# A transformer tower's layer input halved by token and turned by DMA transposes

## The edit

The step `x` leaves TensorE. ScalarE writes the high half of `H` by token, VectorE the low half, both into `HRX`, and SyncE issues two DMA transposes for each group and layer, each of 128x512 16-bit elements, that fill `HTX` by feature. `TT` becomes a pair of halves, made by ScalarE and a new VectorE step `t/D`; the scores become three 16-bit passes, 12 matmuls of 128 columns in place of four 32-bit products. The staging of the expert weights is written as steps of the list (load, arrival, high half, low half, store), and SyncE issues its loads and stores in the list's order, behind the first clearing of `xs`. The semaphores of the inverse roots are merged in one that counts.

```diff
         row("gather/G", 4.7, (), ["embed/D"])
-        row("embed/D", .72, ["gather/G"], ["x/P", "z/D"])
-    row("x/P", .45, [("embed.0/D", "o3.0/G")[l]])
-    row("x/A", 1.25, ["x/P"], ["t/P", "v/P", "sc/P"])
-    row("x/D", .74, ["x/A"])
-    row("t/P", 1.35, ["x/D"])
+        row("embed/D", .72, ["gather/G"], ["x/D", "z/D"])
+    row("x/A", .62, [("embed.0/D", "o3.0/G")[l]], ["x/S"])
+    row("x/D", 1.1, ["x/A"])
+    row("x/S", 3.0, ["x/D"], ["t/P", "v/P", "sc/P"])
+    row("t/P", 1.35, ["x/S"])
     row("t/A", .62, ["t/P"], ["sc/P"])
-    row("v/P", 1.35, ["x/D"])
+    row("t/D", .74, ["t/A"])
+    row("v/P", 1.35, ["x/S"])
     row("v/A", .62, ["v/P"], ["z/P"])
-    row("sc/P", .95, ["t/A"])
+    row("sc/P", .68, ["t/D"])
     row("sc/D", .65, ["sc/P"], ["pt/P"])
     row("sexp/A", 1.2, ["sc/D"], ["ri/D"])
...
-    row("o1/G", 1.5, ["oroot/G"], ["x.1/P", "z.1/D"] if l == 0 else [("res./D", NHS)])
+    row("o1/G", 1.5, ["oroot/G"], ["x.1/D", "z.1/D"] if l == 0 else [("res./D", NHS)])
...
 def stage_rows():
-    return [("stage/A", .55, [], [("stage/D", 4)]), ("stage/D", .62, ["stage/A"], [])]
+    rows = []
+    for k in range(3):
+        before = (f"st{k - 1}/D", 1) if k else ("st2/D", 2)
+        rows += [(f"sl{k}/S", .5, [], [before]), (f"arrive{k}/L", 3.0, [f"sl{k}/S"], []),
+                 (f"st{k}/A", .55, [f"arrive{k}/L"], [("keepw/S", 2)]), (f"st{k}/D", .62, [f"st{k}/A"], [])]
+    return rows + [("keepw/S", .5, ["st2/D"], [])]
...
+SHUTS = {f"{n}.{l}/A": f"{n}.{l}" for l in range(2) for n in ("v", "pt", "up0", "up1", "up2", "up3")}
+SHUTS |= {f"{n}.{l}/D": f"{n}.{l}" for l in range(2) for n in ("t", "sc", "z", "y", "dn")}
...
-ONCE = {"gp/A": ("stage/D",), "B0/D": ("stage/D",), "B1/D": ("stage/D",), "ews/S": ("o1.0/G",), "tab0/D": ("rank/D",)}
+ONCE = {"gp/A": ("keepw/S",), "B0/D": ("keepw/S",), "B1/D": ("keepw/S",), "ews/S": ("o1.0/G",), "tab0/D": ("rank/D",)}
...
     def turn_of(at, g):
-        if at[:5] == "stage":
-            return 4.0 * g - 120.0
+        if at[:2] in ("sl", "st") and at[2] in "012" or at[:3] in ("arr", "kee") and at[4] in "wve":
+            return 12.0 * g - 120.0
         return 1e4 + g if at[0] == "e" and "." not in at else PACE * g - rest[at]
...
-            HTF[l], TT[l] = (feat(cut()) for _ in range(2))
+            HRX[l] = cut().bitcast(F16).rearrange("p (j a d) -> p j a d", j=G, a=2)
+            TT[l] = pair(cut(), KB)
             HTX[l], HTY[l] = (pair(cut(), KB) for _ in range(2))
...
+                def turn_x(g, l):
+                    if g:
+                        for name in ("t", "v", "sc"):
+                            sp.wait_ge(*filled(g - 1, f"{name}.{l}"))
+                    sp.wait_ge(xd_made[l], g + 1)
+                    for j in range(G):
+                        sp.dma_start(HTX[l][:, :, :, j * P:(j + 1) * P].rearrange("p a k t -> p (a k) t"),
+                                     HRX[l][:, j].rearrange("p a d -> p (a d)"), transpose=True).then_inc(hx_ready[l], 16)
+
...
-                for n in range(NSTAGE, 3 * NX):
-                    sp.wait_ge(stage_low, n - NSTAGE + 1)
-                    load_expert(sp, n)
-                    if n % 3 == 2:
-                        keep_weights(n // 3 - 1)
-                keep_weights(NX - 1)
                 clear(0)
+                kept = [0]
                 for at, g in ORDER:
-                    if at == "keep_h/S":
+                    if at in ("x.0/S", "x.1/S"):
+                        turn_x(g, int(at[2]))
+                    elif at in ("sl0/S", "sl1/S", "sl2/S"):
+                        n = 3 * g + int(at[2])
+                        if n >= NSTAGE:
+                            sp.wait_ge(s_slo, NSET + n - NSTAGE + 1)
+                            load_expert(sp, n)
+                    elif at == "keepw/S":
+                        keep_weights(g)
+                    elif at == "keep_h/S":
                         keep_h(g)
...
                 def layer(g, n, stem, l, q):
-                    if stem == "x":
-                        pe.wait_ge((h_ready, out_ready[0])[l], g + 1)
-                        turn(g, H[l], n)
-                    elif stem == "t":
-                        pe.wait_ge(hx_ready[l], g + 1)
+                    if stem == "t":
+                        pe.wait_ge(hx_ready[l], 16 * G * (g + 1))
                         vacant(g, n)
                         for m in range(KB):
...
                             js = slice(j * P, (j + 1) * P)
-                            i = products(ps(g, n)[:, js], [(TT[l][:, k, js], HTF[l][:, k, js]) for k in range(KB)])
+                            i = products(ps(g, n)[:, js], [(ta[:, k, js], xa[:, k, js]) for k in range(KB)
+                                                           for ta, xa in passes(both(TT[l]), HX2[l])])
                         done(g, n, i)
...
                     if stem == "x":
-                        past(g - 1, f"t.{l}", f"v.{l}", f"sc.{l}")
-                        act.wait_ge(*filled(g, n))
-                        act.activation(flat(HTF[l]), ps(g, n)[:], ACT.Copy)
-                        take(g, n, flat(HTX[l][:, 0]))
+                        after(hx_ready[l], 16 * G * g)
+                        act.wait_ge((h_ready, out_ready[0])[l], g + 1)
+                        act.activation(HRX[l][:, :, 0], H[l], ACT.Copy).then_inc(xa_made[l], 1)
                     elif stem == "y":
                         past(g - 1, f"up3.{l}")
                         high(g, n, HTY[l][:, 0], yh_ready[l])
                     elif stem == "t":
                         past(g - 1, f"sc.{l}")
-                        take(g, n, flat(TT[l]), scale=IWS)
+                        act.wait_ge(*filled(g, n))
+                        act.activation(flat(TT[l][:, 0]), ps(g, n)[:], ACT.Copy, scale=IWS).then_inc(th_made[l], 1)
...
+                    elif stem == "st" and q is not None:
+                        c = 3 * g + q
+                        act.wait_ge(stage_full[c % NSTAGE], 16 * (c // NSTAGE) + 16)
+                        if g >= NEW:
+                            act.wait_ge(wt_stored[g % NEW], 16 * (g // NEW))
+                        act.activation(expert_half(c, 0), STAGE[c % NSTAGE], ACT.Copy, scale=WS).then_inc(s_shi, 1)
...
-                    pool.tensor_tensor(NORM[at][3][:], NORM[at][2][:], minus_half[:], ALU.pow).then_inc(rstd_ready[at], 1)
+                    scaled[0] += 1
+                    rooted[at, g] = scaled[0]
+                    pool.tensor_tensor(NORM[at][3][:], NORM[at][2][:], minus_half[:], ALU.pow).then_inc(pool_step, 1)
...
-                            pool.wait_ge(*filled(g - 1, "x.1"))
+                            pool.wait_ge(xd_made[1], g)
                             pool.wait_ge(*taken(g - 1, "z.1"))
...
                     if stem == "embed":
-                        past(g - 1, "x.0")
+                        after(xd_made[0], g)
+                        if g:
+                            dve.wait_ge(*taken(g - 1, "z.0"))
                         dve.wait_ge(emb_ready, 16 * G * (g + 1))
                         dve.tensor_tensor(H[0], EMB, posb[:, None, :].to_broadcast([P, G, D]), ALU.add).then_inc(h_ready, 1)
                     elif stem == "x":
-                        dve.wait_ge(*taken(g, n))
-                        dve.tensor_tensor(flat(HTX[l][:, 1]), flat(HTF[l]), flat(HTX[l][:, 0]), ALU.subtract).then_inc(hx_ready[l], 1)
+                        dve.wait_ge(xa_made[l], g + 1)
+                        dve.tensor_tensor(HRX[l][:, :, 1], H[l], HRX[l][:, :, 0], ALU.subtract).then_inc(xd_made[l], 1)
+                    elif stem == "t":
+                        dve.wait_ge(th_made[l], g + 1)
+                        release(g, n, dve.scalar_tensor_tensor(flat(TT[l][:, 1]), ps(g, n)[:], IWS, flat(TT[l][:, 0]), ALU.mult,
+                                                               ALU.subtract))
...
+                    elif stem == "st":
+                        c = 3 * g + q
+                        dve.wait_ge(s_shi, NSET + c + 1)
+                        dve.scalar_tensor_tensor(expert_half(c, 1), STAGE[c % NSTAGE], WS, expert_half(c, 0),
+                                                 ALU.mult, ALU.subtract).then_inc(s_slo, 1)
```

More of the change, by code:

```diff
@@ L29 @@
 PACE = 16.0
-HOP = {"P": 0.30, "A": 0.22, "D": 0.22, "G": 0.25, "S": 0.1}
+HOP = {"P": 0.30, "A": 0.22, "D": 0.22, "G": 0.25, "S": 0.1, "L": 0.1}
 def layer_rows(l):
@@ L179, in stage_rows @@
 def stage_rows():
-    return [("stage/A", .55, [], [("stage/D", 4)]), ("stage/D", .62, ["stage/A"], [])]
+    rows = []
[4 more added lines that the diff above has]
+    return rows + [("keepw/S", .5, ["st2/D"], [])]
 OPENS = {"score/P": ["A0", "A1"], "vs/P": ["B0", "B1"], "decay/P": ["D"], "router/P": ["rl"], "rank/P": ["rk"]}
-OPENS |= {f"{n}.{l}/P": [f"{n}.{l}"] for l in range(2) for n in ("x", "t", "v", "sc", "pt", "z", "y", "up0", "up1", "up2", "up3")}
```

(56 more changed lines are left out.)

## The program it belongs to

```python
h = emb[x] + pos[:Tx][None, :, :]
for l in range(n_layers):
    residual = h
    q = h @ wq[l]; k = h @ wk[l]; v = h @ wv[l]
    wei = jnp.einsum('btd,bsd->bts', q, k) * inv_sqrt_d
    wei = jnp.where(causal[None], wei, neg_inf)
    attn = jax.nn.softmax(wei, axis=-1)
    z = jnp.einsum('bts,bsd->btd', attn, v) @ wo[l]
    h = _layer_norm(residual + z, ga[l], ba[l])
    m = jax.nn.relu(h @ wup[l] + bup[l]) @ wdown[l] + bdown[l]
    h = _layer_norm(h + m, gm[l], bm[l])
h = h + attn_ref(_layernorm(h), ...)
h = h + ffn_ref(_layernorm(h), ...)   # softmax router, top 2 of 8 experts, shared part
```

## Baseline

| | before |
|---|---|
| device time, median of 3 runs | 2287.35 us (2286.7 to 2288.09) |
| the profiled execution's own time | 2284.49 us |
| its span in the trace | 2282.4 us |
| TensorE (PE) busy | 2152.0 us, 94% |
| VectorE (DVE) busy | 1765.2 us, 77% |
| GpSimd (POOL) busy | 1506.6 us, 66% |
| ScalarE (ACT) busy | 1371.3 us, 60% |

### One profiled run, no edit

The page is one execution under the profiler, slowest core; times in us unless marked ns, Lnnn a source line. Parts: engine busy times, 40 slices in busy tenths (PEclk is TensorE's granted clock), DMA queues, the critical chain, the costliest instruction groups (busy, mean ns, idle before and its releaser), DMA issues. The chain is left out here.

```text
span 2282.4 us, 52030 instructions
## 1 busy us (share of the span) xinstructions
PE 2152.0 (94%) x18981; PEld 1894.2 (83%) x18981; DVE 1765.2 (77%) x4217; ACT 1371.3 (60%) x3091; POOL 1506.6 (66%) x1349
## 2 busy tenths in 40 slices
PE   3389999999999999999999999999997999999998
PEld 2278888888888888888888888888786888888887
DVE  3456788888888888888888888889887566665777
ACT  3456676666766666766667766666642455554555
POOL 0277867777767777677777677766412566664776
PEclk9599999999999999999999999999998999999999
DMA  6800011122211123111222111123343655744775
GB/s 178 308 11 10 11 48 66 61 71 87 82 66 61 62 74 103 64 64 61 68 82 89 66 61 61 66 98 126 112 160 132 202 173 172 252 129 112 220 219 185
DMA packets 135867, 243.71 MB, mean 107 GB/s; under 512 B 22848, under 2 KB 63744, under 8 KB 135616
## 3 DMA queue, kind: packets, MB, share of 16 engines
q1 hardware_dynamic: 98736, 157.87, 19.7%
q0 software_dynamic: 32400, 81.06, 12.0%
q10 hardware_dynamic: 4480, 1.46, 0.4%
HBM read 137.55 MB, written 138.15 MB: 121 GB/s over the span
## 5 line engine op out<-in xcount | busy, mean ns | idle before, releaser
L1472 ACT ACTIVATE arena<-bank,bupc 128x256 f32<-128x256 f32 (+1 forms) x1024 | 391.5, 489 | 167.1 <-PE bank L1184 165.2
L1274 PE MATMUL bank<-Wdn,arena 128*128 128x256 f16 x3072 | 369.8, 274 | 1.0 <-DVE arena L1744 1.0
L1184 PE MATMUL bank<-arena,Wup 128*128 128x256 f16 x3072 | 363.0, 273 | 3.8 <-DVE arena L1706 3.8
L1184 PEld LDWEIGHTS bank<-arena,Wup 128*128 128x128 f16 x3072 | 300.0, 98 | 39.2 <-DVE arena L1706 3.1
L1274 PEld LDWEIGHTS bank<-Wdn,arena 128*128 128x128 f16 x3072 | 297.1, 99 | 38.7 <-DVE arena L1744 1.3
L891 PE MATMUL bank<-arena 128*128 128x256 f16 x2760 | 320.3, 273 | 7.6 <-DMA arena<-x_pairs 6.5
L1593 POOL TENSOR_SCALAR arena<-arena,mv_o,rstd_o 128x256 f32<-128x256 f32 x128 | 182.8, 1432 | 210.1 <-issue 200.7
L891 PEld LDWEIGHTS bank<-arena 128*128 128x128 f16 x2760 | 269.0, 98 | 40.8 <-DMA arena<-x_pairs 9.1
L1428 ACT ACTIVATE arena<-bank 128x512 f32<-128x512 f32 (+2 forms) x352 | 196.7, 562 | 101.6 <-PE bank L1184 58.5
L1744 DVE TENSOR_TENSOR arena<-arena 128x512 f16<-128x512 f32 x256 | 185.5, 733 | 49.9 <-ACT arena L1472 48.3
L1654 POOL DMA_INDIRECT xs_by_expert<-arena,cur x128 | 127.5, 996 | 95.0 <-issue 66.7
(11 more groups left out here) (217 smaller groups left out, 4685.6 us busy)
## 6 DMA issues: line engine op xcount, KB each, us to landing
xs_by_expert<-zero SPq DMA_DIRECT2D x32, 2048.0 KB, 7.9
y_by_slot<-arena SPq DMA_DIRECT2D x71, 256.0 KB, 2.3
h_rows<-arena SPq DMA_DIRECT2D x32, 256.0 KB, 2.1
x_pairs<-arena SPq DMA_DIRECT2D x32, 256.0 KB, 2.0
arena<-x_pairs SPq DMA_DIRECT2D x32, 256.0 KB, 4.7
arena<-h_rows SPq DMA_DIRECT2D x32, 256.0 KB, 5.0
out<-arena SPq DMA_DIRECT2D x32, 256.0 KB, 2.8
expert_weights<-arena SPq DMA_DIRECT2D x10, 768.0 KB, 5.1
```

Source lines behind the costliest of these rows:

```text
L1184: i = pe.matmul(dst, lhs, rhs, start=(n == 0), stop=(n == len(pairs) - 1))
L1274: i = pe.matmul(ps(g, n)[:, j * D:(j + 1) * D], xa[:, k, j * P:(j + 1) * P], wa[:, k], start=q + j + k + p == 0, stop=q == 3 and j == G - ...
L1472: i = act.activation(dst[:, m], ps(g, n)[:, m * GT:(m + 1) * GT], ACT.Relu, scale=IWS, bias=bupc[:, l, 2 * q + m:2 * q + m + 1])
```

## A guess before measuring

The prediction took TensorE to bound the kernel where the change acts, busy 1198.25 of 1200 us from 300 to 1500 us. Its sum was 2287 - 45 + 5 - 5 + 10 = 2252 us, with a range of 2215 to 2305 us.

## Measured

Run time went up by 2.5%.

| | before | changed |
|---|---|---|
| device time, median of 4 runs | 2287.02 us | 2341.73 us (2341.1 to 2346.22) |
| profiled execution: its time, its span | 2284.49, 2282.4 us | 2341.12, 2339.4 us |
| TensorE busy | 2152.0 us | 2150.5 us |
| VectorE busy | 1765.2 us | 1878.1 us |
| first / last cast to `cur` in the rank step starts at | 360.1 / 1724.8 us | 352.3 / 1782.3 us |

The ratio to before is 1.0251, with a 95% interval of 1.0225 to 1.0276: 54.7 us slower. The last line places the loss. The first group's ranks come 8 us earlier, the last group's 57.5 us later, and from there to the end of the span both kernels take 557 to 558 us. The loss lies between, where the groups follow one another. In the middle of the tower stage a group took 48.2 us (two casts at 987.27 and 1035.51 us) and takes 51.2 us now (1019.15 and 1070.33 us).

The account below looks back on a forecast made before the run.

Parts of the forecast that it names:

- TensorE bounds the stage, so what leaves it comes off the end: From 300 to 1500 us TensorE is busy 1198.25 of 1200 us; work removed shortens the kernel nearly whole if operands arrive in time.
- 10 us of waits: Allowance in the sum for TensorE idling when clears or slow DMA transposes delay its turned input: 10 us added.
- Four transposes at 0.136 us leave, twelve short matmuls replace eight 32-bit ones, which saves 45 us: TensorE, per group and layer: about 0.7 us saved, over 64 group-layers 45 us (27 to 56).
- The new VectorE step costs 5 us: VectorE gains a step like the 733 ns row, 47 us over the kernel, going from 86% to some 90% busy; cost 5 us.
- Staging returns 5 us: At the start, 60 to 120 us: staging no longer ahead of the first groups may return about 5 us.
- The way to a slower kernel: Clears or slow transposes add 1 to 2 us TensorE idling to most of 64 turns: near 2330 us; slower by over 0.2%, chance 0.18.

## Review

### Why the prediction was wrong

The main cause: in the new order of steps GpSimd's gather of the next group's rows waits 6.2 us in each group for VectorE's embedding sum, because both use one buffer. That closed a loop over TensorE, VectorE and GpSimd of 51.2 us a group, longer than the 48.5 us for which TensorE had work: 26.8 us from a late down product through TensorE's list to the product that VectorE waits for, 4.2 us over VectorE to the embedding sum, 19.3 us of GpSimd from the gather on without a pause, and 0.9 us over VectorE to the next group's late down product. With a second row buffer and nothing else altered the changed kernel took 2256.0 us in place of 2341.7 us; the kernel before, given the same buffer, stayed at 2282.5 us against 2283.5 us.

- **TensorE bounds the stage, so what leaves it comes off the end.** This is the step that failed. It held for the kernel before (1198 of 1200 us busy) and was taken over to the changed one without asking whether the new list keeps it so. The prediction's sum had no term for it; its 10 us of waits were for the DMA transposes. The loop and the lower clock behind each wait cost 85.7 us. A group of the changed kernel takes 3.0 us more: TensorE waits 2.7 us in it, loses 1.4 us at the lower clock, and has 1.0 us less work, which comes to 3.1 us.
- **Four transposes at 0.136 us leave, twelve short matmuls replace eight 32-bit ones, which saves 45 us.** The direction was right and the bounds held. The short matmul was put between 0.061 us and the 0.098 us of a weight load, with 0.9 us for twelve; it measured 0.063 us, 0.75 us for twelve, near the lower bound. By these rows 0.86 us should go per group and layer, 1.7 us a group; with the second row buffer, at full clock, only 1.0 us went. The same 480 products with `Wup` in five groups took 58.9 us in place of 56.5, and those with `Wdn` 58.6 in place of 57.4, together 0.7 us more a group. Over the whole execution TensorE's busy time fell by 40.0 us (2152.0 to 2112.0 us). Why the other products got dearer in the new order was not tested. So the 45 us were near the truth, with two errors that cancel.
- **The new VectorE step costs 5 us.** No cost of it shows: cutting it in the changed kernel from 512 to 16 elements gave 2343.4 us against 2341.7 us. With the second row buffer VectorE was 92% busy and TensorE waited for it hardly at all. How full VectorE is did not decide this case.
- **Staging returns 5 us.** The direction was right; put into the kernel before and nothing else, the new staging returned 11 us.
- **The way to a slower kernel was seen in the DMA transposes, late behind clears and expert loads, with 2330 us.** The time comes close, the mechanism does not. The transposes of the changed kernel, by their line (duration of the issue in ns, minimum, median, maximum, and time to landing):

```profile
L1148 SPq DMA_TRANSPOSE arena<-arena x128: 1188/1262/2584, 67.8 to 1609.0; - x128
...
DMA to landing us min/median/max: 2.4/2.5/4.7
```

They landed after 2.5 us, 4.7 us at most. TensorE's waits for them, from 0 to 180 us:

```profile
PE bank L1207 <- DMA arena<-arena: 30.0, 4, 19.1
```

Of 32.4 us over the whole kernel these 30.0 us fall in the filling of the pipeline. Even so the first group's ranks came 8 us earlier than before, and from 300 to 1500 us TensorE did not wait for a transpose at all.

With these sizes the best case is 2287 us, less 40 us of TensorE work, less 11 us of staging, 2236 us; with the second row buffer 2256 us was measured. The 20 us between them are idle time of TensorE: 137.4 us over the span (2249.4 less 2112.0), against 117.8 us with the new staging alone. About 8 us of it lie between 60 and 120 us, where TensorE was busy 32.3 us and not 40.1 us; the cause of the rest was not tested.

What links GpSimd to VectorE in the loop is no semaphore; this link is read from the durations. Beside GpSimd's instructions small VectorE operations with an input in PSUM took 0.15 to 0.17 us and a reduction 0.18 us, while a cast of four elements from SBUF took 3.35 us and ended with the third of three GpSimd two-tensor instructions in a row; with reductions in its place the subtractions of two SBUF tensors took 4.69 us for three in place of 1.95 us. The Trainium skill, "SBUF — State Buffer", section "Who interferes with whom", says that VectorE and GpSimd share one pair of SBUF ports, that a cast in a two-port mode and GpSimd block each other fully, and that a VectorE instruction with two SBUF inputs contends with a GpSimd instruction that reads SBUF. These durations agree with it, with one addition: the cast stood not only through the GpSimd instruction that was running when it began, but through the two behind that as well. That this cast ran in a two-port mode no run here shows. Removing the cast alone handed the delay on to the next such instruction.

Which part of the change brings GpSimd to its gather before the embedding sum is done was not isolated. The new staging alone and the 16-bit scores alone leave TensorE without the wait (0.5% faster each), which leaves the layer input turned by DMA, alone or with the others; it was not run alone.

### What to carry to other kernels

A change to the durations or steps that a static scheduler works from can replace every engine's order, as it did here, and then the sum of work saved says only what is possible. Look for the one-buffer waits of the engines that are not the bottleneck: a wait of 6.2 us on GpSimd, 71% busy, made a group 3.7 us longer (51.2 us against 47.5 us). Read the loop by going back from the late instruction of one group until the same instruction of the group before; what does not stand in the loop, however busy it looks, gives nothing when it is removed (the VectorE step cut to 16 elements), and a slow instruction in it may only hand its delay on (VectorE's cast of 3.35 us, replaced by reductions of 0.19 us: 2335.7 us against 2341.7 us).

### What the hardware showed that was not expected

- A VectorE cast of 4 elements lasted up to 3.37 us (median 3.35 us over 32 groups) with GpSimd running instructions of 1.25 us back to back; in the kernel before, in another order of steps, its median was 0.40 us.
- GpSimd pays too: its `tensor_scalar` of 128x256 took 1.75 us (6.98 us for four) while VectorE ran instructions with two SBUF inputs, and 1.22 us (2.43 us for two) a few microseconds earlier.
- A 16-bit matmul of 128 columns with a new weight load each took 0.063 us in a row (0.069 us in the kernel before with 16-bit scores alone), though a weight load is recorded with 0.098 us: recorded durations of a load overlap and were no bound for the rate here.
- After 2.7 us without work TensorE's granted clock was 0.50 (1.2 GHz) for the next 2.8 us, and twelve down products took 2.74 us where others take 1.47 us at 1.00 (2.4 GHz).
